# Score and maximum matmuls of a two-layer attention and expert kernel on two row halves of TensorE

**Profiler page.** How to read it: one execution, slowest core, us unless ns; L and a number is a source line. 1 busy time by engine, 2 the same in 40 slices (tenths; PEclk the granted TensorE clock), 3 DMA queues, 4 the chain that set the end, 5 groups by cost and what they waited for, 6 DMA issues and landing times.

```text
span 1180.8 us, 23332 instructions
## 1 busy us (share of the span) xinstructions
PE 1022.6 (87%) x7545; PEld 538.5 (46%) x7545; DVE 786.7 (67%) x2056; ACT 615.9 (52%) x897; POOL 433.8 (37%) x769
## 2 busy tenths in 40 slices
PE   3799999999999999983999945999999996399993
PEld 1244444444444444461666622444445443166662
DVE  4877788888888888625444437778787874444445
ACT  1167766767676767771333321576666573133331
POOL 5253545353534343331222222334354533222221
PEclk9599999999999999995999975799999997599997
DMA  3365452424242423101111133233445400011114
GB/s 88 61 167 131 97 141 45 90 49 91 48 94 46 92 49 81 49 17 54 39 42 37 40 91 59 55 54 78 96 88 112 92 15 19 27 37 42 41 39 119
DMA packets 82710, 80.12 MB, mean 68 GB/s; under 512 B 10553, under 2 KB 74561, under 8 KB 82593
## 3 DMA queue, kind: packets, MB, share of 16 engines
q1 hardware_dynamic: 71184, 45.48, 20.0%
q0 software_dynamic: 11408, 33.15, 9.7%
HBM read 28.09 MB, written 21.60 MB: 42 GB/s over the span
## 4 chain that ended last, share of the span: by engine, by line
PE 71%; DVE 12%; issue 5%; DMA 3%; ACT 3%; POOL 3%; SPq 2%; POOLq 1%; DVEq 0%; ACTq 0%
PE ps L717 15%; PE ps L748 15%; PE ps L731 13%; PE ps L1384 12%; DVE row_max L936 5%; PE ps L1406 4%; PE ps L1395 3%; PE ps L641 2%; ACT s_act L1349 2%; DMA stack<-max_rows 1%; POOLq L1562 1%; DVE xn L1001 1%; PE ps L650 1%; PE ps L647 1%; DVE x_all L565 1%
## 5 line engine op out<-in xcount | busy, mean ns | idle before, releaser
L936 DVE TENSOR_REDUCE row_max<-ps 128x1 f32<-128x512 f32 x768 | 501.4, 685 | 125.7 <-PE ps L731 121.9
L773 ACT ACTIVATE probs<-ps 128x1024 f32<-128x1024 f32 x384 | 393.4, 1024 | 185.9 <-PE ps L717 183.9
L731 PE MATMUL ps<-stack 96*128 96x512 bf16 x768 | 257.5, 404 | 42.0 <-DVE row_max L936 25.6
L748 PE MATMUL ps<-probs,vpad 128*32 128x256 f32 x3072 | 249.0, 392 | 0.4 <-ACT outT L766 0.3
L717 PE MATMUL ps<-stack 128*128 128x256 bf16 x1536 | 238.4, 278 | 4.3 <-DMA stack<-max_rows 4.3
L717 PEld LDWEIGHTS ps<-stack 128*128 128x128 bf16 x1536 | 120.5, 98 | 173.9 <-issue 126.8
L1384 PE MATMUL ps<-w_exp,s_rowsT 128*128 x312 | 155.8, 623 | 6.7 <-ACT s_act L1349 3.7
L1320 POOL DMA_INDIRECT results<-s_out,s_place x78 | 74.5, 955 | 221.5 <-DVE s_dest L1542 169.6
L731 PEld LDWEIGHTS ps<-stack 96*128 96x128 bf16 x768 | 76.0, 99 | 128.1 <-DVE row_max L936 100.4
L1343 ACT COPY s_hidT<-ps 128x512 f32<-128x512 f32 x78 | 45.7, 586 | 162.2 <-PE ps L1395 162.2
L1530 DVE COPY s_out<-ps 128x128 f32<-128x128 f32 x78 | 22.8, 292 | 138.2 <-PE ps L1406 138.2
(11 more groups left out here) (199 smaller groups left out, 1013.4 us busy)
## 6 DMA issues: line engine op xcount, KB each, us to landing
stack<-parts SPq DMA_DIRECT2D x192, 64.0 KB
rows_in<-zero_rows POOLq DMA_DIRECT2D x21, 520.0 KB, 5.8
w_exp<-in_L_ffn_w_dram POOLq DMA_DIRECT2D x40, 256.0 KB
stack<-parts SPq DMA_DIRECT2D x96, 96.0 KB
stack<-parts SPq DMA_DIRECT2D x192, 32.0 KB
s_rows<-rows_in SPq DMA_DIRECT2D x78, 65.0 KB, 1.8
ctx_sb<-in_ctx_dram SPq DMA_DIRECT2D x16, 256.0 KB, 3.1
w_exp<-results SPq DMA_DIRECT2D x32, 128.0 KB, 2.7
```

What stands on the lines that cost most here:

```text
L731: nc.tensor.matmul(maxs[t], stack[0:MROW, slot, s % 8, NK + t * P:NK + (t + 1) * P], stack[0:MROW, slot, s % 8, 0:NK], start=True, stop=Tr ...
L748: ins = nc.tensor.matmul(oacc[32 * i:32 * i + 32, f, :], vpad[:, f, pp, kt, i, :], probs[:, sp_ % 4, i, :], start=(sp_ % UNIT == 0), stop= ...
L773: nc.scalar.activation(probs[:, s % 4], score[s % 2], ACT.Exp, scale=SCALE).then_inc(z["exp_done"], 1)
L936: nc.vector.tensor_reduce(row_max[:, c2, t, s % 8:s % 8 + 1], maxs[t], axis=AX.X, op=ALU.max, negate=True).then_inc(z["mx_taken"], 1)
```

**Old kernel.**

| | before |
|---|---|
| median of 3 runs | 1180.39 us (1179.67 to 1180.74) |
| profiled execution | 1182.85 us |
| its span | 1180.8 us |
| TensorE matmul busy | 1022.6 us (87%) |
| VectorE busy | 786.7 us (67%) |
| ScalarE busy | 615.9 us (52%) |
| GpSimd busy | 433.8 us (37%) |
| TensorE's share of the chain that ended last | 71% |
| mean granted TensorE clock | 0.924 |

**Task.**

```python
q1 = _split_heads(query @ q1_w.T, B, Nq)
q2 = _split_heads(query @ q2_w.T, B, Nq)
...
attn1 = jax.nn.softmax(jnp.einsum('bhqd,bhkd->bhqk', q1, k1) * SCALE, axis=-1)
attn2 = jax.nn.softmax(jnp.einsum('bhqd,bhkd->bhqk', q2, k2) * SCALE, axis=-1)
lambda_full = lambda_1 - lambda_2 + LAMBDA_INIT
diff_attn = attn1 - lambda_full * attn2
x = jnp.einsum('bhqk,bhkd->bhqd', diff_attn, v1)
...
x = x + _L0_xattn_ref(_layernorm(x, axis=-1), ctx_1024, ctx_1024, ...)
x = x + _L0_ffn_ref(_layernorm(x, axis=-1), ...)
x = x + _L1_xattn_ref(_layernorm(x, axis=-1), ctx_1024, ctx_1024, ...)
x = x + _L1_ffn_ref(_layernorm(x, axis=-1), ...)
```

**Modification.** Halves of the heads on rows 0 to 63 and 64 to 127.

The stack has the first eight heads in rows 0 to 63 and the other eight in rows 64 to 127, six products eight rows apart in each half, three slots of a unit in the place of four of half a unit. A step's four scores are two of either half, a maximum matmul has 62 rows of one half, and the order in a step is: maximum of the lower half, two scores of the upper, the output matmuls, maximum of the upper half, two scores of the lower. The maxima keep two bf16 parts. The rows of ones are written by two DMAs instead of four fills on VectorE, and ten loads fill a unit's stack instead of twenty. The context is loaded 51 steps ahead instead of 32. The remaining edits write the loops without symbolic block counts and permute weights to the new order of the heads.

```diff
-MROW = 96
+HALF = P // 2
+ROW_STEP = 8
+MAX_PARTS = 2
+MROW = HALF - MAX_PARTS
...
-W_LOAD, W_CT, W_K, W_XT, W_Q, W_V = 0, 2, 3, 6, 7, 11
+A_LOAD, A_CT, A_K, A_STATS, A_RSTD, A_XN, A_XT, A_Q, A_V = -51, -38, -35, -36, -35, -34, -32, -30, -26
+A_KEYS, A_QUERIES = -31, -27
+A_MAX = -16
...
-        stack = sb("stack", [P, 4, HH, KQ], BF16)
+        stack = sb("stack", [P, SLOTS_U, HH, KQ], BF16)
...
-            nc.vector.memset(stack[MROW:P, c, :, 0:NK].bitcast(F32), TWO_ONES).then_inc(ones_done, 1)
...
+                for f in range(2):
+                    rows = stack[HALF * f + MROW:HALF * f + HALF].rearrange("p c h k -> p (c h) k")
+                    sp.dma_start(rows[:, :, 0:NK], ones_row[0:MAX_PARTS].rearrange("p (o k) -> p o k", o=1).broadcast_to(
+                        [MAX_PARTS, SLOTS_U * HH, NK])).then_inc(ones_done, 16)
...
-                                src = parts[64 * c_half:64 * c_half + 64, par]
-                                dst = stack[8 * t:8 * t + 8, slot]
...
+                    src = parts[:, u % 2]
+                    dst = stack[t:P:ROW_STEP, slot]
...
-                        for i in range(4):
-                            ins = nc.tensor.matmul(score[s % 2][:, i, :],
-                                                   stack[:, slot, 4 * pp + i, kt * P:(kt + 1) * P],
-                                                   stack[:, slot, 4 * pp + i, NK:KQ], start=True, stop=True)
-                        ins.then_inc(z["qk_done"], 1)
...
-                            nc.tensor.matmul(maxs[t], stack[0:MROW, slot, s % 8, NK + t * P:NK + (t + 1) * P],
-                                             stack[0:MROW, slot, s % 8, 0:NK], start=True, stop=True
-                                             ).then_inc(z["mx_ready"], 1)
...
+            def score_pair(g, f):
...
+                if g >= 2:
+                    pe.wait_ge(z["exp_done"], g - 1)
+                for i in range(2):
+                    rows = stack[HALF * f:HALF * f + HALF, slot, s // KT * 2 + i]
+                    nc.tensor.matmul(score[g % 2][:, 2 * f + i, :], rows[:, kt * P:(kt + 1) * P], rows[:, NK:KQ],
+                                     start=True, stop=True).then_inc(z["qk_done"], 1)
+
+            def maximum(m, f):
...
+                if m:
+                    pe.wait_ge(z["mx_taken"], 2 * m + f - 1)
+                rows = stack[HALF * f:HALF * f + MROW, slot, s // QT]
+                nc.tensor.matmul(maxs[f], rows[:, NK + t * P:NK + (t + 1) * P], rows[:, 0:NK],
+                                 start=True, stop=True).then_inc(z["mx_ready"], 1)
+
+            def outputs(p):
...
+                pe.wait_ge(z["exp_done"], p + 1)
+                for i in range(4):
+                    ins = nc.tensor.matmul(oacc[32 * i:32 * i + 32, col, :], vpad[:, col, pp, kt, i, :],
+                                           probs[:, p % 4, i, :], start=(s == 0), stop=(s % 8 == 7),
+                                           skip_group_check=True)
...
+                m, p = layer.step(g, A_MAX), layer.step(g, A_PV)
+                for f in range(2):
+                    if m is not None:
+                        maximum(m, f)
+                    if layer.step(g, 0) is not None:
+                        score_pair(g, 1 - f)
+                    if f == 0 and p is not None:
+                        outputs(p)
+                for name, u in layer.jobs(g):
+                    job(name, u)
```

More of the change, by code:

```diff
@@ L65 @@
 class Layer:
-    loops = 2
-    tail = 2
     def __init__(self, n):
@@ L73, in __init__ @@
         self.units = 2 * B if self.diff else B
-        self.pairs = self.units // 2
         self.steps = self.units * UNIT
+        self.span = range(A_LOAD, self.steps + R_SCATTER - UNIT + 1)
         self.order = {}
-        for g in range(-PAIR, self.steps + 2 * PAIR):
+        for g in self.span:
             for job in self.jobs(g):
[L79 to L84, removed]
@@ L86, in ends @@
-    def ends(self, u):
-        return not self.diff or u % 2 == 1
-    def jobs(self, g):
[L91 to L109, removed]
+                self.order[job] = len(self.order)
@@ new lines, in unit, with lead, end, chunk @@
+    def unit(self, g, p):
+        u, w = divmod(g - p, UNIT)
+        return u if w == 0 and 0 <= u < self.units else None
+    def lead(self, g, p):
+        u = self.unit(g, p)
+        return u if u is not None and (not self.diff or u % 2 == 0) else None
+    def end(self, g, p):
+        u = self.unit(g, p)
+        return u if u is not None and (not self.diff or u % 2 == 1) else None
+    def chunk(self, g, p):
+        c, w = divmod(g - p, UNIT // 2)
+        return c if w == 0 and 0 <= c < 2 * self.units else None
@@ new lines, in step @@
+    def step(self, g, p):
+        return g - p if 0 <= g - p < self.steps else None
+    def jobs(self, g):
+        found = [("ct", self.lead(g, A_CT)), ("k", self.unit(g, A_K)), ("xt", self.lead(g, A_XT)),
+                 ("q", self.unit(g, A_Q)), ("v", self.lead(g, A_V)), ("mt", self.chunk(g, A_MT)),
+                 ("ot", self.unit(g, P_OT)), ("on", self.end(g, P_ON)), ("proj", self.end(g, P_PROJ)),
+                 ("rt", self.end(g, R_XT)), ("rs", self.end(g, R_SCORE)), ("rc", self.end(g, R_COUNT))]
+        return [(name, u) for name, u in found if u is not None]
@@ L138, in live @@
     def live(self, f, n):
-        return self.it is not None or 0 <= f(self.j) < n
+        return 0 <= f(self.j) < n
     def some(self, f, least):
[L143 to L154, removed]
@@ L474, in start_vector @@
         def start_vector(dve):
-            for c in range(2):
-                nc.vector.memset(zero_view(c), 0.0).then_inc(zero_done, 1)
+            zero_stack(nc.vector, 0)
+            zero_stack(nc.vector, 2)
             transposed(dve, range(FIRST))
@@ new lines, in send_maxima @@
+            def send_maxima(c):
+                slot, h = c // 2 % SLOTS_U, 4 * (c % 2)
+                sp.wait_ge(z["job_taken"], layer.order[("mt", c)] + 1)
+                for f in range(2):
+                    sp.dma_start(stack[HALF * f + MROW:HALF * f + HALF, slot, h:h + 4, NK:KQ],
+                                 max_rows[HH * f:HH * f + HH, c % 2, :]).then_inc(z["mrow_in"][c % 2], 16)
+            for g in layer.span:
+                u = layer.lead(g, A_LOAD)
+                if u is not None and u > 0:
+                    load_context(u)
+                c = layer.chunk(g, A_MT)
+                if c is not None:
+                    send_maxima(c)
+                u = layer.unit(g, A_KEYS)
+                if u is not None:
+                    spread(u, True)
+                u = layer.unit(g, A_QUERIES)
+                if u is not None:
+                    spread(u, False)
+                if n == 0 and g == layer.steps + UNIT:
@@ new lines, in transpose_experts @@
+            def transpose_experts(k):
+                if k == 0:
+                    pe.wait_ge(w_exp_in, 16 * W_EXP_DMAS[0])
+                    pe.wait_ge(z["exp_done"], layer.steps)
+                if k >= 4:
+                    pe.wait_ge(Z[0]["wt_copied"], k - 3)
+                for c in range(FC):
+                    ins = nc.tensor.transpose(ps[:, k % 4, c * P:(c + 1) * P],
+                                              w_exp[:, k // E, k % E, c * P:(c + 1) * P], ident[:])
+                ins.then_inc(Z[0]["wt_done"], 1)
@@ new lines, in att_tensor @@
+            for g in layer.span:
+                if n == 0 and g == A_V + 1:
+                    late_tensor(pe)
+                if n == 0 and 0 <= g - layer.steps - WT_AT < 3 * E:
+                    transpose_experts(g - layer.steps - WT_AT)
+                m, p = layer.step(g, A_MAX), layer.step(g, A_PV)
+                for f in range(2):
+                    if m is not None:
[6 more added lines that the diff above has]
+                    job(name, u)
@@ new lines, in att_scalar @@
+            for g in layer.span:
+                u = layer.unit(g, P_O)
+                if u is not None:
+                    act.wait_ge(z["pv_done"], UNIT * (u + 1))
+                    if u:
+                        act.wait_ge(z["job_ready"], layer.order[("ot", u - 1)] + 1)
+                    nc.scalar.copy(outT[:], oacc).then_inc(z["o_taken"], 1)
+                if layer.step(g, 0) is not None:
+                    act.wait_ge(z["qk_done"], 4 * (g + 1))
+                    if g >= 4:
+                        act.wait_ge(z["pv_done"], g - 3)
+                    nc.scalar.activation(probs[:, g % 4], score[g % 2], ACT.Exp, scale=SCALE).then_inc(z["exp_done"], 1)
+                for name, u in layer.jobs(g):
+                    take(name, u)
+                k = g - layer.steps - WT_AT
+                if n == 0 and 0 <= k < 3 * E:
+                    act.wait_ge(Z[0]["wt_done"], k + 1)
+                    nc.scalar.copy(w_exp[:, k // E, k % E, :], ps[:, k % 4, :]).then_inc(Z[0]["wt_copied"], 1)
@@ L824, in att_vector, with rows_of, chain @@
```

(149 more changed lines are left out.)

827 lines of the change are left out of this document (314 added, 513 removed).

**Predicted.** The prediction took TensorE to bound the attention stages before the change and VectorE after. Saving 0.19 us over about 350 steps (66 us) plus 3 us net at the start took 1180 to 1111 us, range 1070 to 1165 us.

**After the run.** New time over old: 0.9611, so faster.

The changed kernel takes 1134.34 us (median of 4 runs, 1131.34 to 1138.62) beside 1180.57 us before: a ratio of 0.9611, 95% interval 0.9579 to 0.9644, or 46 us less. 69 us less had been forecast.

A forecast was written before the change was run, and what follows sets the result against it.

The forecast's parts named there:

- the mechanism: Attention stages: TensorE sets the pace; score and maximum matmuls on opposite row halves overlap, as output matmuls on column quarters do.
- The size of the block: Attention step on TensorE: scores with maxima would take about 0.6 us a step, from 1.01 us.
- The step before: Attention stages before the change: 434 row-maximum reductions between 100 and 500 us, two a step, give 1.84 us a step.
- The step after: Attention stages after the change: taken as 1.65 us a step, 0.19 us less, as VectorE won't run without gaps.
- TensorE's own work: Attention step after the change: TensorE would take about 1.45 us with its other jobs.
- VectorE then limits: Attention step after the change: VectorE sets the pace, its work unchanged at 1.50 us, two reductions being 1.37 us of it.
- The start: Kernel start: four fills of ones leave VectorE, first reductions come sooner; larger stack loads take part back, 3 us net.
- 350 steps: Attention stages: about 350 of the 384 steps, in which both kinds of matmul run, gain 0.19 us each: 66 us.

**Why the prediction was right, and why the saving was 46 us and not 69 us.**

Right was the mechanism. TensorE was full in the attention steps; a maximum matmul on one half of the array's rows and two score matmuls on the other now run at the same time. The main cause of the measured outcome is this overlap: from the first to the last exponential of the two attention stages, 45.3 of the 47.6 us between the spans were saved. With the outputs at the end of the step, and all score and maximum matmuls put on the same 64 rows, which leaves everything else of the change but the overlap, the 144 steps from the 65th to the 209th exponential of layer 0 took 1.84 us each at a granted clock of 1.00, as before the change; with the halves apart they took 1.69 us. With each maximum put before the scores of its own half, in the kernel as changed, the time rose by 89 us to 1223 us, a part of it from a lower granted clock (0.96 from 100 to 450 us, 1.00 with the overlap); where the clock was 1.00 a step took 1.92 us, against 1.71 us with the overlap. So in the order of the change the overlap is worth more than the 46 us, and the rest of the change takes a part back (1.92 us a step without overlap, 1.84 us before). The order of maxima and scores alone, put into the kernel before, gave 1181.48 us, no difference.

The size of the block was right: scores and maxima were forecast at about 0.6 us a step, and the two blocks take 0.28 and 0.32 us. The Trainium skill's page "TensorEngine Tiling (Array Packing)", section Key Properties, says that different tiles can load weights and multiply in parallel; the trace agrees, as the maximum and the scores start at the same 301.53 us.

Of the prediction's terms, these came out otherwise:

- The step before was taken as 1.84 us, from 434 reductions over 400 us. The reductions of that layer end at 491 us, before the stretch does; over the 391 us the step is 1.80 us, and by the exponentials of both layers it is 1.81 us (the middle steps of layer 0 do take 1.84 us). This made the forecast saving 0.03 us a step too large.
- The step after was taken as 1.65 us and was 1.69 us. This term was mis-sized, and the runs show what holds the step there: the outputs between the two pairs. Moved to the end of the step they give 1.64 us a step over both layers and 1115.95 us, 18 us less. The prediction had spoken of the order nowhere, except that TensorE waits in order. The first output group of each unit waits for ScalarE's copy, and the second score pair waits behind it: 20.7 us idle over the run, 0.3 us before. With that one group in 16 moved alone, the wait was 2.0 us and the time 7 us less. The other 11 us go with the place of the remaining 15 groups.
- TensorE's own work was taken as 1.45 us a step after the change. In the 144 steps its matmuls are busy for 223.4 of 247.5 us, 1.55 us a step, where they had been for 258.0 of 266.0 us, 1.79 us a step. So 0.24 us of work went and not 0.39 us. Of the 0.15 us that are missing, 0.05 us had been waits and no work before. The other 0.10 us is what added changes of shape would cost, by an estimate: in 80 of these steps a small matmul of 128 rows stands between the second pair and the next maximum, which is two changes of about 0.09 us each that the kernel before did not have.
- "VectorE then limits" was wrong as it stood. 0.21 us more of VectorE work in every step, 80 us in all, cost 19 us, and 7 us on the kernel before. VectorE is nearer to the limit, but it does not set the pace alone. None of the engines is full (TensorE 351 and VectorE 328 of 390 us), and they wait for each other.
- The start was to give 3 us and gave 1.1 us: the first reduction came 5.1 us earlier, the first exponential 1.1 us.
- 350 steps were counted to gain, and 382 step intervals did. This error and the too large saving a step partly cancel, which is luck.

So 0.12 us a step (1.81 less 1.69) times 382 intervals gives 46 us, where 0.19 us times 350 had given 66 us.

Why outputs between the pairs cost the 11 us beyond the waits is argued, not shown. In a step with a small matmul of 128 rows, TensorE changes between shapes four times: before and behind the outputs, before and behind the small matmul. With the outputs at the end of the step it does so three times. With maxima of 62 rows and scores of 128 rows, which change shape at every turn, a start came 0.32 us behind the one before, against 0.23 us behind a maximum of 96 rows, so a change costs about 0.09 us. TensorE's busy time is 1.52 us a step with the outputs last and 1.55 us as changed. The Trainium skill's page "TensorEngine Tiling (Array Packing)", section Key Properties, says: "Changing tiling mode (not just tile) drains the TensorE"; the 0.32 us against 0.23 us agree with it.

**What to carry to other kernels.**

Where TensorE is full and its matmuls contract over at most 64 rows, pair each with one on the other row half and keep the pairs side by side; here that gave 0.15 us of 1.84 us a step with nothing between the pairs. Count the changes of shape and put in-order waits at the end of a step, since what stands behind a waiting group waits too. And a control that is to take an overlap away must be read in the timeline first: neighbours of opposite halves overlap wherever they touch.

**What the runs showed of the hardware.**

- Matmuls on opposite row halves overlap for the most part: a 62 x 512 maximum and two 64 x 256 scores start together, and the next pair starts 0.28 us later. On the same rows, one behind the other, the maximum takes 0.23 us to the next start and the two scores 0.22 us.
- A change between 62-row and 128-row matmuls costs about 0.09 us either way (0.32 against 0.23 us), one from bf16 matmuls of 128 rows and 128 columns to the outputs' 128 rows and 32 columns in fp32 as much (0.32 against 0.23 us), and one from 96 to 128 rows nothing visible. With two or three more of them a step, a kernel took 2.06 us a step where the one without them, and without overlap too, took 1.84 us.
- In the run with all scores and maxima on the lower 64 rows, the row of a stretch gave a granted clock of 1.00 while the matmuls took 1.5 to 1.7 times as long. The stretch (busy time of each engine, clock, DMA), then the outputs' group and a maximum in it, which take 0.64 and 0.39 us elsewhere:

```profile
110.00:130.00 20.00, 20.00 (x100) 6.51 (x98) 9.35 (x14) 8.00 (x10) 4.10 (x8) 1.00 0.26 74
```

```profile
112.00 1.08 PE L712 MATMUL ps<-probs,vpad 128*32 128x256 f32 x8
113.01 0.60 PE L698 MATMUL ps<-stack 62*128 62x512 bf16 x1
```

A maximum has this length where a row does show the lower level of the clock, 1.2 GHz. This is the run with halves apart and the outputs last, from 40 to 50 us (granted clock 0.50):

```profile
40.00:50.00 10.00, 8.85 (x19) 2.22 (x18) 8.20 (x16) 0.95 (x2) 1.76 (x6) 0.50 0.01 4
39.90 0.60 PE L698 MATMUL ps<-stack 62*128 62x512 bf16 x1
```

The trace of the run on the lower rows holds no record of the clock before about 177 us, and a stretch without one shows 1.00. The lengths fit 1.2 GHz until then, though TensorE was busy without a break from 60 us on. So a granted clock of 1.00 is best checked against the length of a known matmul. Why that run was so slow there stays open.
